# The last three steps of a routed layer moved behind the next layer's step sizes, and a wait split in three

### What is the reference?

```python
# mixer
u = jax.nn.silu(jnp.einsum('ble,fe->blf', xc, in_w) + in_b)
A = -jnp.exp(A_log)
delta = jax.nn.softplus(jnp.einsum('ble,fe->blf', u, dt_w) + dt_b)
Bt = jnp.einsum('ble,ne->bln', u, Bp_w) + Bp_b
Ct = jnp.einsum('ble,ne->bln', u, Cp_w) + Cp_b
def step(h, inp):
    d_, b_, c_, u_ = inp
    dA = jnp.exp(d_[..., None] * A)
    h = dA * h + (d_ * u_)[..., None] * b_[:, None, :]
    y = jnp.einsum('ben,bn->be', h, c_)
    return (h, y)
# routed layer, on the layer norm of h, added to h
y_all = jnp.einsum('bsd,tod->bsto', x, W) + b
out = jnp.take_along_axis(y_all, idx4, axis=2)[:, :, 0]
```

### What does the change do?

Of the 16 steps, the last three (13, 14, 15) leave the place behind product 15 and follow the projections of chunk 0. The copies of tiles 13 and 14 stand after the exponentials of chunk 0's step sizes and after their Ln; the last three adds stand after chunk 0's ReLU and, for tile 14, after the first drive. The B/C product uses bank 0 instead of bank 4 and waits for u alone; the first projection of chunk 1 moves behind the first state rows and the last add. The write of each third has a semaphore of its own: scan tiles 0, 1 and 2 wait for thirds 0, 1 and 2, and the gathers for all three.

```diff
-ROUTE_STEPS = {12: 1, 13: 2, 14: 3, 15: 10}
+ROUTE_STEPS = {12: 1, 13: 2, 14: 3, 15: 7}
+LATE = SORTED - 2
...
-        sorted_out_saved = signal("sorted_out_saved", 16 * 3)
+        sorted_out_saved = [signal(f"sorted_out_saved{r}", 16) for r in range(3)]
... SP, save_sorted
-                                 sorted_out[:, third * r:third * (r + 1), :]).then_inc(sorted_out_saved.sem, 16)
+                                 sorted_out[:, third * r:third * (r + 1), :]).then_inc(sorted_out_saved[r].sem, 16)
... POOL, gather_out
-                pool.wait_ge(sorted_out_saved.sem, sorted_out_saved.at(b, 16 * 3))
-                alone(pool)
+                for r in range(3):
+                    pool.wait_ge(sorted_out_saved[r].sem, sorted_out_saved[r].at(b, 16))
+                    alone(pool)
... ACT
                     nc.scalar.activation(delta[:, 0, cols], delta[:, 0, cols], ACT.Exp,
                                          scale=-1.0).then_inc(sp_exp.sem, 1)
+                sorted_copy(b, LATE)
...
                 soften(0, 3)
+                sorted_copy(b, LATE + 1)
                 act.wait_ge(dt_relu.sem, dt_relu.at(b, NH))
... PE
-                pe.wait_ge(sorted_added.sem, sorted_added.at(b, SORTED))
-                alone(pe)
                 pe.wait_ge(u_ready.sem, u_ready.at(b, EC))
                 alone(pe)
                 for e in range(EC):
                     for half in range(NH):
-                        last = mm(ps[2 * NS * half:2 * NS * (half + 1), 4, :], bc_w[:, e, :],
+                        last = mm(ps[2 * NS * half:2 * NS * (half + 1), 0, :], bc_w[:, e, :],
...
                 project_step(0, 0)
                 project_step(0, 1)
-                project_step(1, 0)
                 pe.wait_ge(bc_split.sem, bc_split.at(b, 1))
                 alone(pe)
+                for s in range(begun, SORTED + 1):
+                    route_step(b, s)
                 state_rows(0)
+                pe.wait_ge(sorted_added.sem, sorted_added.at(b, SORTED))
+                alone(pe)
+                project_step(1, 0)
                 project_step(1, 1)
                 state_rows(1)
                 state_rows(2)
... DVE
+                for s in range(done, SORTED):
+                    finish_sorted(b, s - 1)
                 dve.wait_ge(dt_relu.sem, dt_relu.at(b, NH))
                 dve.wait_ge(sp_ln.sem, sp_ln.at(b, 1))
                 tt(delta[:, 0, :], delta[:, 0, :], du[:, 0, :], ALU.add).then_inc(delta_ready.sem, 1)
...
                 make_drive(0)
+                finish_sorted(b, SORTED - 1)
                 for k, (c, n) in enumerate(SCAN_TILES):
...
-                    if k == 0:
-                        dve.wait_ge(sorted_out_saved.sem, sorted_out_saved.at(b, 16 * 3))
+                    if k < 3:
+                        dve.wait_ge(sorted_out_saved[k].sem, sorted_out_saved[k].at(b, 16))
                         alone(dve)
```

More of the change, by code:

```diff
@@ L969, in _ @@
                         sorted_deviation(b)
-                    for j in range(turned, min(turned + ROUTE_STEPS.get(n, 0), SORTED)):
+                    for j in range(turned, turned + ROUTE_STEPS.get(n, 0)):
                         sorted_copy(b, j)
@@ L1843, in _ @@
                 dve.wait_ge(bc_mm.sem, bc_mm.at(b, 1))
-                ts(bc_full, ps[0:NH * 2 * NS, 4, :], bc_b[:, 0:1], None, ALU.add)
+                ts(bc_full, ps[0:NH * 2 * NS, 0, :], bc_b[:, 0:1], None, ALU.add)
                 dve.drain()
```

### What did one profiled run look like?

One profiled execution on the slowest core, in us unless ns is written; L12 is line 12 of the kernel. 1 busy time (PEld: TensorE's weight loads), 2 busy tenths in 40 slices (PEclk: granted clock), 3 DMA queues, 4 the chain that ended last, 5 costly groups with the idle time before them and its releaser, 6 DMA issues.

```text
span 5148.3 us, 70454 instructions
## 1 busy us (share of the span) xinstructions
PE 4343.1 (84%) x20739; PEld 1932.9 (38%) x20739; DVE 3924.9 (76%) x6749; ACT 2201.1 (43%) x2939; POOL 2323.7 (45%) x1526
## 2 busy tenths in 40 slices
PE   6878998788978888788987889879898788988986
PEld 2316342263413534144341633316333163422633
DVE  6797768877598776977669776797767977688774
ACT  1452355424454244532545325452354423554243
POOL 1593117831286312952139522494116931178312
PEclk8879898798978899788997889879898788987998
DMA  6350424414243222423134231441414404244042
GB/s 210 132 179 36 77 70 155 166 40 77 72 159 138 65 52 96 168 105 79 39 120 172 77 79 44 143 168 51 91 64 139 172 36 75 70 154 170 30 87 70
DMA packets 189136, 531.26 MB, mean 103 GB/s; under 512 B 23772, under 2 KB 68160, under 8 KB 181248
## 3 DMA queue, kind: packets, MB, share of 16 engines
q1 hardware_dynamic: 180312, 502.16, 31.9%
q0 software_dynamic: 8368, 23.73, 1.4%
HBM read 457.92 MB, written 67.11 MB: 102 GB/s over the span
## 4 chain that ended last, share of the span: by engine, by line
PE 43%; DVE 22%; issue 18%; POOL 8%; ACT 4%; DVEq 3%; DMA 1%; SPq 1%; POOLq 0%; ACTq 0%
POOL buf_scan L819 6%; DVE part_max L2032 5%; PE ps L1449 5%; DVE buf_scan L1903 5%; PE ps L1540 5%; PE ps L1261 4%; PE ps L1481 3%; PE ps L1522 3%; PE ps L1387 3%; PE ps L1213 2%; PE ps L1407 2%; DVE buf_du L1927 2%; PE ps L1235 2%; PE ps L1326 2%; PE ps L1281 2%
## 5 line engine op out<-in xcount | busy, mean ns | idle before, releaser
L819 POOL TENSOR_TENSOR buf_scan<-buf_scan,buf_decay 128x1024 f32<-128x1024 f32 x512 | 1195.3, 2355 | 153.4 <-DVE buf_scan L1903 153.4
L2032 DVE TENSOR_REDUCE part_max<-ps 128x1 f32<-128x512 f32 (+3 forms) x1216 | 730.0, 656 | 193.9 <-PE ps L1484 119.7
L1026 ACT ACTIVATE ps<-buf_delta,neg_a 128x1024 f32<-128x1024 f32 x512 | 572.5, 1118 | 679.6 <-DVE buf_scan L1903 676.1
L1117 ACT ACTIVATE buf_decay<-ps 128x1024 f32<-128x1024 f32 (+2 forms) x640 | 593.8, 938 | 593.8 <-PE ps L1522 591.0
L1301 PE MATMUL ps<-buf_scan,ident 64*64 64x512 f32 x4096 | 761.1, 827 | 36.0 <-POOL buf_scan L819 35.0
L864 POOL TENSOR_SCALAR_AFFINE_SELECT buf_decay<-buf_decay 128x256 f32<-128x256 f32 (+1 forms) x384 | 190.0, 498 | 1139.1 <-ACT buf_decay L1117 1137.8
L1291 PE MATMUL ps<-w_v,pick_state 96*128 96x512 bf16 x1024 | 419.6, 502 | 322.8 <-DVE xT L1884 170.7
L1903 DVE TENSOR_TENSOR_SCAN buf_scan<-ps,xT 128x1024 f32<-128x1024 f32 x256 | 581.2, 2280 | 25.1 <-ACT ps L1026 25.1
L1903 DVE TENSOR_TENSOR_SCAN buf_scan<-ps,xn 128x1024 f32<-128x1024 f32 x256 | 581.8, 2280 | 16.6 <-ACT ps L1026 16.2
L1291 PEld LDWEIGHTS ps<-w_v,pick_state 96*128 96x128 bf16 x1024 | 68.8, 105 | 920.0 <-DVE xn L1884 370.1
L1540 PE MATMUL ps<-buf_decay,buf_du 128*32 128x512 f32 (+3 forms) x3072 | 327.8, 499 | 11.2 <-POOL buf_decay L864 10.7
(11 more groups left out here) (264 smaller groups left out, 7322.2 us busy)
## 6 DMA issues: line engine op xcount, KB each, us to landing
buf_decay<-c_rows_dram SPq DMA_DIRECT2D x512, 512.0 KB, 3.9
buf_u<-qk_parts SPq DMA_DIRECT2D x192, 128.0 KB, 5.2
buf_decay<-sorted_h_dram SPq DMA_DIRECT2D x27, 640.0 KB, 5.8
sorted_out_dram<-buf_scan SPq DMA_DIRECT2D x27, 640.0 KB, 3.3
w_stream<-in_w_moe SPq DMA_DIRECT2D x8, 2048.0 KB, 10.0
w_stream<-w_sorted SPq DMA_DIRECT2D x8, 2048.0 KB, 7.7
buf_y<-in_c_trig SPq DMA_DIRECT2D x8, 2048.0 KB, 9.0
buf_delta<-w_sorted SPq DMA_DIRECT2D x9, 1792.0 KB, 8.8
```

What stands on the lines that cost most here:

```text
L819: nc.gpsimd.tensor_tensor(scan[:, k % RING, :], scan[:, k % RING, :], c_rows[:, k % RING, :], ALU.mult).then_inc(read_out.sem, 1)
L1026: nc.scalar.activation(decay[decay_slot(k)], delta[:, c, :], ACT.Exp, scale=neg_a[:, n, c:c + 1]).then_inc(decay_ready.sem, 1)
L1117: nc.scalar.activation(probs_view(n % PROBS, cols, heads), heads_view(2 + 2 * (n % SLOTS), cols, heads), ACT.Exp, scale=float(DH) ** -0.5) ...
L2032: nc.vector.tensor_reduce(part_max[:, i, s0 // HALF, heads[0]:heads[-1] + 1], raw_view(bank, cols, heads), AX_X, ALU.max)\
```

### How fast was the old version?

| | before |
|---|---|
| median of three runs | 5153.04 us |
| the profiled execution: its own time, its span | 5150.18 us, 5148.3 us |
| busy: PE, DVE, ACT, POOL | 84%, 76%, 43%, 45% of the span |
| mean granted TensorE clock | 0.869 |
| chain that ended last, by engine | PE 43%, DVE 22%, issue 18%, POOL 8%, ACT 4% |
| second pass: last add of the routed layer starts | 775.66 us |
| second pass: POOL's first multiply of the scan, then its first drive | 797.35 us, 804.41 us |

### Faster or slower?

The kernel now needs 0.68% more time.

The kernel got slower: 5182.55 us (median of six runs, 5178.77 to 5190.88) against 5151.68 us for the kernel before on the same chip, a ratio of 1.0068 with a 95% interval of 1.0058 to 1.0078. That is 30.9 us, or 3.9 us for each of the eight passes.

A forecast was written before the change was run, and what follows sets the result against it. Each pass was taken as bound by one chain from input product to scan. Scan 1 2.7 us later made 21 us over eight passes; with half clock, 3 us a pass was taken: 5177 us, 8 in 10 between 5160 and 5196.

The forecast's parts named there:

- the sum: Total at scan tile 1: 2.7 us later a pass, 21 us over eight passes, taken as 3 us with half clock.
- the order alone: Chunk 1's projections on PE only after the last add: scan tile 1 starts 2.7 us later a pass.
- The rival: Late projections keep PE at full clock, saving about 2.4 us a pass: about 5155 us; within 0.2% 0.12, faster 0.06.
- the clock: PE idles before 792 us, then may project at half clock: up to 2 us more a pass.

### Why the prediction came close, and which term was too small

The main cause, shown by a run: scan tile 1 waits for the step sizes of chunk 1, and the change put their projections on PE behind the last add of the routed layer, which itself stands behind the first drive. Scan tile 1 came 4.3 us later by it in the second pass. With that one wait aimed at the routed tile that really shares the banks (tile 13, not tile 14), and all else of the change kept, the kernel took 5151.3 us, 1.0013 times the kernel before (1.0003 to 1.0022), where the change as made took 1.0068 times. What the last 0.13% is was not tried.

Point by point, times of the second pass, counted from the copy of the 13th of the 15 routed tiles, which the change leaves in its place:

- Forecast: the SiLU and with it the B/C product come 3.4 us sooner, because two copies leave ACT's queue in front of the SiLU. Measured: 3.5 us (5.07 to 1.56).
- Forecast: scan tile 0 starts 2.6 us sooner, as one copy ahead of the Ln and the last add ahead of scan 0 give back 0.4 us each. Measured: 3.0 us. The copy and the add cost about 0.5 us together.
- Forecast: the last add comes about 21.0 us behind the copy, and chunk 1's projections only then. Measured: 20.3 us, and the trace shows PE waiting 2.71 us for that add.
- Forecast: the two projections take 7.0 us, and scan tile 1 is 2.7 us late; half clock on PE might add up to 2 us, of which the sum took 0.3. Here the prediction was too low: the two projections took 8.80 us in the second pass and scan tile 1 was 4.3 us late; over the eight passes they took 9.39 us on average, 2.3 us above the 7.1 at full clock and so above the forecast's upper bound for this term too. The mechanism was named, and the term was given too small a size. With three products whose results nobody reads put into the gap, the granted clock stayed at 1.00, the projections took 7.11 us, scan tile 1 was 2.6 us late where the order alone had been forecast at 2.7, and a pass got 2.2 us shorter (626.4 to 624.2 us). By the distance of passes about half of the loss is thus the half clock; by whole times it is less, as that kernel still took 22.1 us more than the kernel before, against 30.9. Over all passes the projections of all chunks were busy 271.9 us against 253.1 us before, 18.8 us more for the same 512 instructions.
- Forecast: the gathers end near 806 us in the old count, 4 us later at POOL's first drive, and this is hidden. Measured: the first drive is 4.3 us later (33.10 to 37.40 us behind the copy). The size is right partly by luck: the gathers and the multiply behind them held POOL almost as long, but what the drive waited for last (0.23 us) was ACT's copy, which hangs on scan tile 1. With half of the gathers left out the kernel still took 5183.1 us, so in this kernel they cost nothing.
- The rival, that late projections keep PE warm and pay for themselves, did not come: PE had idled before them, so they ran in part at half clock themselves. Nor did the work that the rival counted on get faster: the first four projection instructions of chunk 2 took 3.35 to 3.62 us in the eight passes after the change and 3.43 to 3.62 before. With the wait on tile 13 the projections of chunk 1 start early and run at full clock, and in the second pass those four still took 3.62 us. In the kernel before, second pass:

```profile
805.13 3.62 PE L1281 MATMUL ps<-buf_u,dt_w 128*128 128x512 f32 x4
```

- The forecast also said that the state rows and the drive of tile 1 and ACT's copy were all done under scan 0 before the change. The drive was not: it started at 797.19 us, behind scan 0. The sum is not touched, as it compares the start of scan tile 1 with its start before.

The Trainium skill, page "TensorE: Matmul & The Clock Gate", section "HAM oscillation — how this bites in real kernels", describes a matmul kernel in which waits between bursts of products throttle the clock, so that the next burst begins cold. The trace agrees, with a wait for an add in place of its wait for a DMA: 0.50 was granted from 798 to 800 us behind a wait of 2.71 us, and 1.00 in the same stretch of work once the wait was filled.

Where the 3.0 us gained at scan tile 0 went: tile 1 could not use them, since its state rows and step sizes come from the same PE queue. Even with the wait on tile 13, tile 1 starts only 0.3 us sooner in the second pass than before (26.96 against 27.30 us), because the two projections, 7.0 us, now begin behind the first state rows, and before one of them stood ahead of these. In that kernel the chain of waits then runs through the write of the last third and the gathers on POOL; that these are its next limit is read from the chain and was not tried.

In sum, the forecast was 24 us above the kernel before, and the measured loss is 30.9 us. The order was forecast at 21 us and measured at 22.1, the loss that is left with the clock kept up; the clock was put at 0.3 us a pass and took 2.3 us of projection time. That the total came as near as this is partly luck: scan tile 1 was 4.9 us late on average over the eight passes, and a pass grew by only 4.1. Where the rest is made up was not traced.

### What carries over to other kernels?

When a piece of work is pushed behind a later stage, look at what else waits for its end: here a gain of 3 us on the first scan tile was overpaid on the second, since a wait for "all 15 tiles" came along where only the tile that shared the banks was needed. Before moving a producer, narrow every wait on it to the buffer that is really reused. And a new idle gap on PE costs a second time when the clock falls in it (here 8.51 to 10.12 us instead of 7.1 for the work behind it): price that work at either level.

### What did the runs show of the hardware?

The clock fell although PE was not wholly idle: from 790 to 796 us of the changed kernel it was busy 1.24, 1.34 and 0.22 of each 2 us, at 1.00, and the clock fell in the next 2 us (0.74). The moment was not the same in the same order of work on PE: with half of the gathers left out, the clock of the second pass fell before the wait for the last add, behind an idle time of 1.40 us, so that the product of the last routed tile already took 1.94 us instead of 1.13, and the 16 projection instructions 10.03 instead of 8.80. Within the changed kernel these instructions took from 8.51 to 10.12 us from pass to pass. So a single pass is a poor measure of that term, and all eight are a better one.
